# Two gated layers on one core: the work between the layers is put inside the attention's last slots and the expert loop

## What was changed

The norm of layer 1 for batches 0 to 2 is done inside layer 0's slots: mean, centring, squares and variance in the slots of the next batch, the rescaling, the transposes and the logits in the last slots. The routing is done batch by batch: the first batch's in the last slots, the others' between expert steps; the fourth batch's norm, transposes and logits also stand between expert steps (it is first needed at step 96). The expert weights are loaded in four groups of four experts each and earlier, and cut into leading and lesser halves group by group; the lesser halves of weights and activations are made by GpSimd instead of VectorE. The bias sum becomes one matmul of 512 columns a chunk, against a block matrix of the biases, from one transpose of the shares a batch; the bias of chunk 0 is added at step 8. The hardware loops over the expert steps are unrolled, and step 0 and 1 of `up` are issued in the attention's last slots. Buffers move to suit. The diff is cut to its core.

```diff
+        ORDER = {(0, 0): 0, (1, 0): 1, (0, 1): 2, (1, 1): 3, (0, 2): 4, (0, 3): 5, (1, 2): 6, (1, 3): 7}
+        b2_blocks = [w[:, 0:4, :].rearrange("p a c -> p (a c)") for w in att_t]
+        share_t = [q2[0][:].bitcast(F32)[:, b * P:(b + 1) * P] for b in range(B)]
+
+        def lesser_group(which, g):
+
+            n = ORDER[which, g]
+            return whole_chunks if n == 0 else small[:, (n - 1) * PER * F1:n * PER * F1]
+
+        def lesser(which, e):
+
+            return lesser_group(which, e // PER)[:, e % PER * F1:(e % PER + 1) * F1]
...
+        turned_x = [xnt[:, b, 1:S + 1].rearrange("p (t c) -> p t c", c=C) for b in range(B)]
+
+        def normed_x(L, b):
+
+            return xn[:, b * T:(b + 1) * T, :] if L == 0 else turned_x[b]
+
         sq = vbd[:].rearrange("p k t c -> p (k t c)")[:, 0:NT * C].rearrange("p (t c) -> p t c", c=C)
+        last_sq = pos2.rearrange("p (t c) -> p t c", c=C)
+
+        def squares(L, b):
+
+            return last_sq if L and b == B - 1 else sq[:, b * T:(b + 1) * T, :]
...
+            sp.wait_ge(pv_psum, (SLOTS // 2 - 1) * U)
+            for g in range(GROUPS):
+                some = slice(g * PER, (g + 1) * PER)
+                sp.dma_start(up_w[:, some, :], w1_1[some].rearrange("e c f -> c e f")).then_inc(experts1_loaded[g], 16)
+                for f in range(F1 // P):
+                    sp.dma_start(down_w[:, some, f, :],
+                                 w2_1[some, f * P:(f + 1) * P, :].rearrange("e p c -> p e c")).then_inc(experts1_loaded[g], 16)
+            sp.wait_ge(b2_cleared, 1)
+            for i in range(T):
+                sp.dma_start(att_t[i // 4][i * E1:(i + 1) * E1, i % 4, :], b2_1).then_inc(b2_loaded, 16)
...
+            def smaller_x(b):
+
+                pool.wait_ge(x_hi_ready, b + 1)
+                nc.gpsimd.tensor_tensor(x_lo[:, b * S:(b + 1) * S], xnt[:, b, 1:S + 1], x_hi[:, b * S:(b + 1) * S],
+                                        ALU.subtract).then_inc(x_lo_ready, 1)
+
+            def smaller_weights(which, g):
+
+                n, some = ORDER[which, g], slice(g * PER, (g + 1) * PER)
+                whole, leading = ((up_w, up_hi), (down_w.rearrange("p e f c -> p e (f c)"),
+                                                  down_hi.rearrange("p e f c -> p e (f c)")))[which]
+                pool.wait_ge(w_hi_ready, n + 1)
+                if n:
+                    pool.wait_ge(w_lo_ready, n)
+                else:
+                    pool.wait_ge(zb_psum, SLOTS)
+                nc.gpsimd.tensor_tensor(lesser_group(which, g).rearrange("p (e f) -> p e f", e=PER), whole[:, some, :],
+                                        leading[:, some, :], ALU.subtract).then_inc(w_lo_ready, 1)
+
+            pool.wait_ge(z_psum, SLOTS)
+            nc.gpsimd.memset(b2_blocks[0], 0.0)
+            nc.gpsimd.memset(b2_blocks[1], 0.0).then_inc(b2_cleared, 1)
+            smaller_x(0)
+            smaller_weights(0, 0)
+            smaller_weights(1, 0)
+            smaller_weights(0, 1)
+            smaller_weights(1, 1)
+            smaller_weights(0, 2)
+            smaller_weights(0, 3)
+            smaller_x(1)
+            smaller_weights(1, 2)
+            smaller_weights(1, 3)
+            smaller_x(2)
+            smaller_x(3)
+
+            pool.wait_ge(acc_ready, NT * E1)
...
+            def leading_weights(which, g):
+
+                some = slice(g * PER, (g + 1) * PER)
+                act.wait_ge(experts1_loaded[g], 16 * 3)
+                if which and g == GROUPS - 2:
+                    act.wait_ge(x_ready, 2 * B)
+                whole, half = ((up_w, up_hi), (down_w, down_hi))[which]
+                nc.scalar.copy(half[:, some], whole[:, some]).then_inc(w_hi_ready, 1)
...
+            def at_expert(n):
+
+                middle(n)
+                if n == 1:
+                    leading_weights(1, 2)
+                if n == 2:
+                    leading_weights(1, 3)
+                if n == 4:
+                    copy_shares(0)
+                if n == 7:
+                    bias_of(0)
+                if n == 9:
+                    square(1, B - 1)
+                if n == 11:
+                    bias_of(1)
+                if n == 12:
+                    root(1, B - 1)
+                if n == 13:
+                    copy_shares(1)
+                if n == 18:
+                    copy_x(1, B - 1)
+                if n == 19:
+                    leading_x(B - 1)
+                if n == 23:
+                    copy_shares(2)
+                if n == 29:
+                    routing_exp(1)
+                if n == 38:
+                    copy_shares(3)
+                if n > E1 and n % E1 == 11 and n // E1 + 1 < NT // 4:
+                    bias_of(n // E1 + 1)
...
+                if h > 2 * NH and h % (2 * NH) == 7:
+                    square(1, h // (2 * NH) - 1)
+                if h == SLOTS:
+                    for b in range(B - 1):
+                        root(1, b)
...
+                if h == SLOTS:
+                    for b in range(B - 1):
+                        copy_x(1, b)
+                    leading_x(0)
+                    leading_weights(0, 0)
+                    leading_weights(1, 0)
+                    leading_weights(0, 1)
+                    leading_weights(1, 1)
+                if h == SLOTS + 1:
+                    leading_x(1)
+                    routing_exp(0)
+                    leading_x(2)
+                    leading_weights(0, 2)
+                    leading_weights(0, 3)
+
+            for e in range(NT // 4 * E1):
+                at_expert(e)
...
+            def share_out(b):
+
+                some = slice(b * T, (b + 1) * T)
+                n = some.stop - some.start
+                part = [w[:, some, :] for w in rt]
+                total, inverse, above = stat[:, 1, some], stat[:, 2, some], stat[:, 3, some]
+                dve.wait_ge(r_exp, b // (B - 1) + 1)
+                do(nc.vector.tensor_reduce(total, part[1], AX, ALU.add))
+                do(nc.vector.reciprocal(inverse, total))
+                do(nc.vector.tensor_tensor(part[2], part[1], wide(inverse, E1), ALU.mult))
+                for t in range(some.start, some.stop):
+                    last = nc.vector.max(top8[:, t, :], rt[2][:, t, :])
+                do(last)
+                fourth = top8[:, some, 3:4].to_broadcast([P, n, E1])
+                dve.wait_ge(masks_ready, 1)
+                do(nc.vector.tensor_tensor(part[3], part[2], fourth, ALU.is_gt))
+                do(nc.vector.tensor_tensor(part[4], part[2], fourth, ALU.is_equal))
+                do(nc.vector.tensor_reduce(above, part[3], AX, ALU.add))
+                one_dim = lambda ap: ap.rearrange("p t e -> p (t e)")
+                do(nc.vector.tensor_tensor_scan(one_dim(part[5]), one_dim(carry[:, some, :]), one_dim(part[4]), 0.0, ALU.mult, ALU.add))
+                do(nc.vector.tensor_tensor(part[5], part[5], wide(above, E1), ALU.add))
+                do(nc.vector.tensor_scalar(part[6], part[5], 4.0, None, ALU.is_le))
+                do(nc.vector.tensor_tensor(part[4], part[4], part[6], ALU.mult))
+                do(nc.vector.tensor_tensor(part[3], part[3], part[4], ALU.add))
+                do(nc.vector.tensor_tensor(part[2], part[2], part[3], ALU.mult))
+                do(nc.vector.tensor_reduce(total, part[2], AX, ALU.add))
+                do(nc.vector.reciprocal(inverse, total))
+                nc.vector.tensor_tensor(share[:, some, :], part[2], wide(inverse, E1), ALU.mult).then_inc(share_ready, 1)
...
+            def add_expert(n):
+
+                k, e = n // E1, n % E1
+                dve.wait_ge(down_psum, n + 1)
+                dve.wait_ge(share_ready, k // W1B + 1)
+                if e == 0 and k:
+                    dve.wait_ge(b2_ready, k + 1)
+                for t in range(4):
+                    i = n * 4 + t
+                    whole, part = gate1[:, k * 4 + t, :], ps[:, 4 + e % 2, t * C:(t + 1) * C]
+                    weight = share[:, k * 4 + t, e:e + 1]
+                    if i >= 4:
+                        dve.wait_ge(acc_ready, i - 3)
+                    if n == 0:
+                        nc.vector.tensor_scalar(acc[:, t, :], part, weight, None, ALU.mult).then_inc(acc_ready, 1)
+                    else:
                         nc.vector.scalar_tensor_tensor(
-                            out=dst, in0=ps[:, 4 + e % 2, t * C:(t + 1) * C],
-                            scalar=share[:, bass.ds(k * 4 + t, 1), e:e + 1].rearrange("p a c -> p (a c)"), in1=src,
-                            op0=ALU.mult, op1=ALU.add).then_inc(acc_ready, 1)
-
-            split_middle(0, 0)
-            dve.wait_ge(b2_ready, NT // 4)
-            with dve.Fori(0, NT // 4 - 1) as k:
-                chunk(k, True)
-            chunk(NT // 4 - 1, False)
-
-            dve.wait_ge(acc_ready, PLACES * 4 + NT // 4 * E1 * 4)
```

(232 more changed lines are left out.)

206 lines of the change are left out of this document (52 added, 154 removed).

## The program it belongs to

```python
x = L0_attn_hidden_states                      # (4, 1024, 128)
xn = _layernorm(x, axis=-1)
s = _L0_attn_ref(xn, ...)                      # 16 heads, softmax per chunk of 64 keys
g = _silu(_L0_ffn_ref(xn, ...))                # 8 experts, one chosen for each batch
x = x + s * g
xn = _layernorm(x, axis=-1)
s = _L1_attn_ref(xn, ...)                      # 8 heads, causal
g = _silu(_L1_ffn_ref(xn, ...))
x = x + s * g

def _L1_ffn_ref(...):                          # E = 16 experts, K = 4, width 256
    probs = softmax(x @ router_w + router_b)
    topw, topi = top_k(probs, K)
    topw = topw / sum(topw)
    c = sum(one_hot(topi, E) * topw)           # (tokens, 16), the shares
    for e in range(E):                         # every expert on every token
        hmid = gelu(x @ w1[e] + b1[e])
        acc += (hmid @ w2[e] + b2[e]) * c[:, e]
```

## Baseline

| | |
|---|---|
| median of three runs | 2735.19 us (2734.91 to 2736.3) |
| the profiled execution | 2735.75 us, its span 2733.8 us |
| TensorE (PE) busy in the span | 2547.8 us, 93% |
| VectorE (DVE) | 2211.5 us, 81% |
| ScalarE (ACT) | 1800.1 us, 66% |
| GpSimd (POOL) | 1634.4 us, 60% |
| the chain that ended last | PE 82%, DVE 8%, ACT 5%, issue 4%, POOL 1% |

### Its profile

How to read it: one execution, slowest core, us unless ns; L and a number is a source line. 1 busy time by engine, 2 the same in 40 slices (tenths; PEclk the granted TensorE clock), 3 DMA queues, 4 the chain that set the end, 5 groups by cost and what they waited for, 6 DMA issues and landing times.

```text
span 2733.8 us, 46531 instructions
## 1 busy us (share of the span) xinstructions
PE 2547.8 (93%) x15572; PEld 1185.2 (43%) x15572; DVE 2211.5 (81%) x2559; ACT 1800.1 (66%) x3519; POOL 1634.4 (60%) x1411
## 2 busy tenths in 40 slices
PE   6899999999999999999999966999997989898987
PEld 3334444444444444444443325777762334343433
DVE  6388998989998989989889964888884777777775
ACT  5566666666666666666666634888884666656663
POOL 1288988888988889888888940000000554555455
PEclk9999999999999999999999985999996999999999
DMA  4000000000000000000000002000000000000000
GB/s 97 0 1 1 1 1 1 1 1 1 1 1 1 1 1 1 1 1 1 1 1 1 1 8 62 1 0 0 0 1 0 1 1 9 1 9 1 9 1 9
DMA packets 25880, 15.87 MB, mean 6 GB/s; under 512 B 8393, under 2 KB 23769, under 8 KB 25689
## 3 DMA queue, kind: packets, MB, share of 16 engines
q1 hardware_dynamic: 25688, 13.43, 1.9%
HBM read 11.33 MB, written 2.10 MB: 5 GB/s over the span
## 4 chain that ended last, share of the span: by engine, by line
PE 82%; DVE 8%; ACT 5%; issue 4%; POOL 1%; DMA 0%; SPq 0%; ACTq 0%; DVEq 0%; POOLq 0%
PE ps L1389 17%; PE ps L1354 8%; PE ps L1355 7%; PE ps L1331 6%; PE ps L1377 4%; PE ps L1652 4%; PE ps L1317 2%; PE ps L1544 2%; PE ps L1546 2%; PE ps L1545 2%; PE ps L1530 2%; PE ps L1532 2%; PE ps L1531 2%; PE ps L1406 2%; DVE negm L1112 2%
## 5 line engine op out<-in xcount | busy, mean ns | idle before, releaser
L414 POOL TENSOR_TENSOR att_t<-att_t,big 128x512 f32<-128x512 f32 x768 | 986.4, 1284 | 119.4 <-ACT big L601 10.0
L601 ACT ACTIVATE big<-ps 128x512 f32<-128x512 f32 x1024 | 556.0, 595 | 294.4 <-PE ps L1355 291.3
L881 DVE TENSOR_REDUCE negm<-ps 128x16 f32<-128x1024 f32 x512 | 617.4, 1206 | 37.5 <-PE ps L1332 36.4
L895 DVE TENSOR_TENSOR big<-big,ps 128x1024 f32<-128x1024 f32 x512 | 610.5, 1214 | 31.0 <-PE ps L1377 30.2
L1389 PE MATMUL ps<-big 128*64 128x512 f32 x2048 | 496.9, 606 | 1.4 <-DVE big L895 1.4
L1354 PE MATMUL ps<-qhi,kst 128*128 128x512 f16 x1024 | 392.8, 384 | 5.7 <-ACT big L601 4.8
L1355 PE MATMUL ps<-q,kst 128*128 128x512 f16 x1024 | 390.1, 381 | 0.0
L455 POOL TENSOR_TENSOR att_t<-att_t,big 128x512 f32<-128x512 f32 (+3 forms) x256 | 232.5, 933 | 168.7 <-ACT big L741 167.6
L741 ACT ACTIVATE big<-ps 128x512 f32<-128x512 f32 (+3 forms) x384 | 178.6, 490 | 171.7 <-PE ps L1639 100.7
L1112 DVE TENSOR_REDUCE negm<-ps 128x1 f32<-128x128 f32 (+7 forms) x256 | 189.6, 753 | 81.5 <-PE ps L1615 77.1
L437 POOL MEMSET wq_dup<- 128x64 f32 x1 | 0.2, 151 | 423.5 <-DVE big L1069 423.5
(11 more groups left out here) (233 smaller groups left out, 4771.4 us busy)
## 6 DMA issues: line engine op xcount, KB each, us to landing
x_sb<-in_L_attn_hidden_states SPq DMA_DIRECT2D x4, 512.0 KB, 4.8
big<-in_L_ffn_W SPq DMA_DIRECT2D x8, 256.0 KB, 2.9
big<-in_L_ffn_w SPq DMA_DIRECT2D x1, 2048.0 KB, 9.5
out_x<-x_sb SPq DMA_DIRECT2D x4, 512.0 KB, 3.3
big<-in_L_attn_Wqkv SPq DMA_DIRECT2D x1, 768.0 KB, 7.8
big<-in_L_attn_w_q SPq DMA_DIRECT2D x1, 512.0 KB, 5.5
big<-in_L_attn_w_o SPq DMA_DIRECT2D x1, 512.0 KB, 6.3
vcur<-in_positions SPq DMA_DIRECT2D x2, 256.0 KB, 3.7
```

The costliest lines, as they stand in the source:

```text
L414: last = nc.gpsimd.tensor_tensor(w, e[:, 0] if u == 1 else w, e[:, u], ALU.add)
L601: nc.scalar.activation(weights_of(h)[:, u, :], ps[:, 2 + u % 2, :], ACT.Exp).then_inc(e_ready, 1)
L881: nc.vector.tensor_reduce(negm[h % 2][:, t, 0:16], s_ps.rearrange("p (u c r) -> p c u r", u=U, c=NCH), mybir.AxisListType.XY, ALU.max, neg ...
L895: nc.vector.tensor_tensor(e, e, ps[:, 5, :].unsqueeze(1).to_broadcast([P, 2, BANK]), ALU.mult).then_inc(p_ready, 1)
```

## On the chip

Run time went down by 1.3%.

The changed kernel takes 2700.07 us (2699.05 to 2701.26), against 2735.05 us for the kernel before in the same comparison: a ratio of 0.9874, 95% interval [0.986, 0.9889], some 35 us faster. The profiled execution has a span of 2699.5 us.

The account below looks back on a forecast made before the run. The prediction took no engine to bound the passage between the layers, and TensorE to bound the expert steps. Its terms, -79 + 10 + 16 + 5 - 4 = -52 us, gave 2683 us, between 2668 and 2701 us.

Parts of the forecast that it names:

- The passage of 79 us: Between layer 0's last product and the first expert matmul, engines take turns; nearly all 79 us were to leave the path.
- TensorE keeps 10 us of work in the steps: Expert steps: bias matmuls, about 8 us at full clock, and about 2 for the fourth batch's logits and transposes.
- Bursts on VectorE and ScalarE: Expert steps: three routings and the last batch's norm stop TensorE 12 us; ScalarE's added copies and table loads, 4 more.
- the sum: The forecast's terms for the whole kernel added up: -79 + 10 + 16 + 5 - 4 = -52 us.
- Slots and tail get 5 us longer: Layer 0's attention slots and tail: the norm and first routing inserted there were to lengthen them by 5 us.
- Unrolling gives back 4 us: Expert steps: unrolling the hardware loops was to give back about 4 us of loop heads.

## Afterwards

### Why the prediction was right in its sign and put the gain too high

The kernel is faster, 2700.07 us, just inside the forecast range of 2668 to 2701 us; 52 us were forecast and 35 came.

The main cause. Two things made the kernel faster, and one gave part back. First, what still had to be done between the layers runs inside the attention's last slots: with the same work called after the last slot the kernel took 2723.36 us, so the overlap is worth 23.3 us. Second, the bias sum costs 6.9 us on TensorE (eight matmuls of 0.86 us) instead of a serial stage of 27 us; put alone into the kernel before, in place, it already brought 16.2 us (2717.59 against 2733.77 us), and by the traces its move among the steps makes that 20. Against that, the norm and the routing that were moved among slots and steps cost more than they freed: the changed kernel without the overlap is only 10.4 us faster than the kernel before, 10 us less than the moved bias by itself accounts for. The 128 expert steps got 32.3 us longer: 9.9 us of work that TensorE took over, 16.9 us in which it waits, and 5.2 us by a granted clock that fell to 0.50 behind the three longest waits.

Step by step:

- "The passage of 79 us goes off the path." Right: from the last addition to x to the first expert's lesser part on VectorE it went from 83.5 to 0 us. (The 79 us were read up to the first expert's matmul.)
- "TensorE keeps 10 us of work in the steps." Right: 6.9 us of bias matmuls, 1.7 of logits, 0.9 of the last batch's transposes, 0.4 of those of the shares.
- "Bursts on VectorE and ScalarE stop TensorE for 16 us, since the slack of 0.38 us a step takes a part." The stops came as forecast: TensorE was without work for 19.7 us of the steps, against 2.8 before (all of that at their two ends), 16.9 more. Partly by luck: a routing is a block of 5.5 us on VectorE and not 4, since an operation of a quarter of the width took 0.29 us and not a quarter of 0.69, and the three later routings alone make 12.0 us of stops; how the other 4.9 us divide between the last batch's norm and ScalarE's work no run shows. What the sum put at nothing is TensorE's clock behind the stops. Without the three later routings the kernel took 2682.21 us and its steps 17.2 us less: 12.0 us fewer stops, and 5.2 us because the granted clock stayed at 1.00, where with them it was 0.50 for 10.2 us. So this term is 22.4 us (32.3 less 9.9) and not 16.
- "Slots and tail get 5 us longer, because TensorE is the limit in the slots and VectorE waits anyway in the tail." This is the step that failed: 17.8 us. In the slots each batch's norm costs 2.1 us, 6.2 in all (with 0.2 us won before them), since TensorE waits there for VectorE's row maxima: these waits grew from 11.7 to 16.9 us. With the norm's passes narrowed to a sixteenth the kernel took 2699.94 us and the delay stayed, as a short VectorE operation then waited for GpSimd's addition to end and took 1.27 us. In the tail, 11.6 us: the first routing took 11.1 us where a later one takes 5.5, since GpSimd's subtractions of the weights' halves ran beside it (7.6 us with writes of zeros in their place), and it stands ahead of the last addition in VectorE's order; beside it TensorE's logit matmuls, 7.1 us, stand ahead of the last products. Taking away either one brought 2.0 and 0.8 us only, as the other then set the end; both at once were not tried.
- "Unrolling gives back 4 us." Wrong: 0. In the looped steps TensorE was busy for 338.3 of 339 us, so there was nothing to give back. 16 looped steps took 42.16 us; 16 unrolled ones took 43.02 us with one bias matmul of 0.86 us, so 42.16 without it.

With the measured sizes: -83.5 + 9.9 + 22.4 + 17.8 = -33.4 us, which is the difference between the two traces up to the end of the steps. Except for the passage, every term that missed did so toward too large a gain. The time lies inside the range by 0.9 us, which is owed to the width of the range and not to the sum.

### What to carry to other kernels

Serial work moved among the steps of a full pipeline stops the limiting engine wherever a block is longer than that engine's lead, whatever the mean slack says. Here a block of 5.5 us, at a mean slack of 0.38 us a step, stopped TensorE for 4.0 us, and the lower clock behind the stop took 1.7 us more. So read both from the trace: the idle time, and how long the same work takes. Cutting the block into pieces of a step's slack is the thing to try next; no run here shows it. Before moving a serial stage, look whether it is serial only by its handshakes; merging the small matmuls in place gave nearly half of this gain. And where VectorE's operations wait for long ones of GpSimd, a pass's cost is set by where it falls among them, and making it narrower can save nothing.

### What the runs showed of the hardware

VectorE's operations with two SBUF inputs took 1.8 to 2.3 us instead of 0.29 (0.42 for the scan) beside GpSimd's subtractions of 128x1024, and 0.29 us beside its memsets. A VectorE scalar operation of 128x8, 0.17 us alone, took 1.27 us and ended with GpSimd's addition. A reduction beside the same subtractions kept its 0.29 us. The granted TensorE clock, 0.50 when the bias stage began, was 1.00 in its second half where eight float32 matmuls of 512 columns ran back to back, and stayed at 0.50 (1.2 of 2.4 GHz) all through the stage of before, where matmuls of 128 columns took turns with transposes and copies. Behind each of three stops in the steps, in which TensorE had no work for 3.8 to 4.4 us, it was 0.50 for 3.4 us, and the three together cost 5.2 us; with the routings left out it was 1.00 throughout these steps. In the kernel with fewer logits it fell to 0.50 within 8.4 us in which TensorE had no work.
